# Node passes by pairs of blocks, merge addresses by fours, and a power on GpSimd for the inverse root

## The chip, the cores and the metric

The kernel runs on one core of one Trainium2 chip. The metric is the device time of one execution in microseconds. The median of three runs of the kernel before is 5537.09 us.

## The reference

A graph of 6250 nodes (rows of 256 numbers) and 100000 edges, sorted by target. What is computed, cut to what matters:

```python
def _L0_gnn_ref(x, ...):                       # x: the rows after a first layernorm
    h = x @ w_in + b_in
    for l in range(2):
        xn = _layernorm(h, ln1_g[l], ln1_b[l])
        q, k, v = xn @ wq[l] + bq[l], ...      # 8 heads of 32
        # attention over the edges that end at a node, and over the node itself
        agg = segment_sum(softmax(q[dst] . k[src] * scale) * v[src], dst)
        h = h + agg @ wo[l] + ...
        xn2 = _layernorm(h, ln2_g[l], ln2_b[l])
        h = h + gelu(xn2 @ w1[l] + b1[l]) @ w2[l] + b2[l]      # 256 -> 1024 -> 256
    return h
x = x + _L0_gnn_ref(_layernorm(x), ...)
n = _layernorm(x)
gate = n @ wr + br                              # one number a row
y = (gelu(n @ w1 + b1) @ w2 + b2) * gate        # kept for the 3124 rows of the largest gates
x = x + n + where(selected, y, 0)
```

All of it is in float32.

## The kernel before

The nodes lie in 49 blocks of 128 rows (the last has 106). One program runs through phases, each closed by a barrier of all engines: `plan_steps` sorts the edges into steps and writes tables to HBM; then `node_pass("first")`; then, for each of two layers, `edge_pass` (the gathers and sums over the edges), `merge_ends` (adds what lies at the ends of tiles of edges) and another `node_pass` ("middle", then "last"); then `select_and_store`. The change touches the node passes and `merge_ends`, and with them the sizes of some tables.

**Node passes.** A turn handles one block at a time. `WEAVES` writes out by hand the order of the stages within a turn, and every engine goes through the same list: a stage of the block that has just begun ("new"), of the one begun a turn earlier ("old"), of the one before that ("older"). Two lanes of buffers alternate. `blocks_of` peels the first turns and the last ones off and runs the rest in a hardware loop, two turns an iteration. Every engine takes its instructions strictly in this order and waits on semaphores that count the steps of the other engines (`RoleProgress`).

- "first", per turn: `norm_in` (layernorm on DVE, transposes on PE, a copy on ACT), `project` (PE) and `project_in` (DVE), `norm_q`, `qkv` (PE, 768 columns), `qkv_out` (DVE, with the products of each node with itself).
- "middle", per turn: `merge` (three DVE operations on sums and values), `turn_agg`, `attend` and `attended`, `norm_ff`, the two halves of the feed-forward layer's first product (`ffn_1`, `ffn_1b`, eight chunks of 128 hidden columns, gelu on ACT), `ffn_2` and `ffn_out`, `norm_q`, `qkv`, `qkv_out`.
- "last" has `norm_out`, `out_1`, `out_1b`, `out_2`, `gate` and `y_out` (the second feed-forward layer) in place of the attention's projections.

The layernorm (`norm`, lines 1404 to 1423) is a chain on DVE: statistics, moments, variance plus epsilon, minus half of it, then a first guess of the inverse root from the bits of the variance (two integer operations), three newton steps of two operations each, and at the end one operation over the 256 columns. Each step waits for the one before. Nothing of it runs on another engine; POOL (GpSimd) only issues the weight loads at the start of a node pass.

The transposed rows and the projections share one PSUM tile of a lane, the hidden columns have one tile of 1024 columns for each lane (`ph`), and `last` has one more for each lane (`sums`).

**merge_ends.** 61 merges, in bodies of four: DVE makes four one-hot matrices, then loads four addresses of the accumulator from SBUF into registers one by one (`value_load`, line 1052), PE loads its own four addresses likewise (line 1094) and does a product for each, and DVE adds each product to its place in `acc`, in order.

## Time and profile before

| | |
|---|---|
| median of three runs | 5537.09 us (5527.41 to 5552.84) |
| the profiled execution | 5588.87 us, its span 5587.2 us |
| mean granted TensorE clock | 0.883 of full speed |
| PE, PE weight loads | 74%, 51% of the span |
| DVE, ACT, POOL | 67%, 36%, 33% of the span |

The shares are means over phases with different limits: the two edge passes take some 3000 us of the span, the three node passes 2165 us, the two runs of `merge_ends` some 270 us. A row of the trace gives the start of an instruction (or of a run of like ones) in us from the span's start, its length, the engine, the line of the kernel, and in brackets how long the engine had been idle and what ended that. A pitch is the distance of two starts.

### The profile page before, as it was taken

The numbers are of one execution on the slowest core, as the hardware profiler recorded it, in microseconds if no ns is written. First come the engines' busy times: TensorE is split into PE (matmuls) and PEld (weight loads), VectorE is DVE, ScalarE is ACT, GpSimd is POOL, SyncE is SP. The second block draws the span as 40 slices with busy tenths as digits, with TensorE's granted clock in tenths as the row PEclk, the third lists the DMA queues.
The fourth block names the chain that finished last, engine by engine and source line by source line (L and its number), as shares of the span: only waits on it lengthen the run. The fifth ranks groups of instructions, "written<-read, shape, count | busy, mean of one in ns | idle before, by whom it ended". The sixth has DMA issues, their size and how long they took to land. (4 is left out here: it accounts for less than half of the span.)

```text
span 5587.2 us, 98238 instructions
## 1 busy us (share of the span) xinstructions
PE 4112.1 (74%) x20040; PEld 2822.9 (51%) x20041; DVE 3757.3 (67%) x10283; ACT 1995.1 (36%) x5821; POOL 1822.2 (33%) x1734
## 2 busy tenths in 40 slices
PE   3666677877778755888885777777777847999994
PEld 1333344444444433666663444444444426888884
DVE  5887667777767764666665777777767745666665
ACT  0111344444444430222222444444444503444441
POOL 1000556656656520000004665665656500000000
PEclk8777789889989986999997898998989968999997
DMA  3111656656656521111114565565656401000001
GB/s 69 56 56 59 178 164 182 184 169 177 179 163 186 176 84 36 43 43 44 44 40 142 168 180 166 175 183 170 176 163 176 144 14 59 23 23 23 23 23 49
DMA packets 350247, 616.01 MB, mean 110 GB/s; under 512 B 109990, under 2 KB 201446, under 8 KB 350022
## 3 DMA queue, kind: packets, MB, share of 16 engines
q0 software_dynamic: 136960, 447.68, 27.0%
q1 hardware_dynamic: 213222, 167.60, 10.2%
q8 instruction: 25, 0.41, 0.0%
q14 instruction: 40, 0.33, 0.0%
HBM read 563.05 MB, written 52.83 MB: 110 GB/s over the span
## 5 line engine op out<-in xcount | busy, mean ns | idle before, releaser
L661 POOL DMA_INDIRECT edge_kv<-kv,edge_idx x1664 | 1777.8, 1068 | 2389.0 <-DMA edge_idx<-step_src 1246.2
L840 PE MATMUL edge_sums<-edge_kv,edge_sel 128*128 128x272 f32 x3328 | 1057.9, 444 | 622.6 <-ACT edge_sums L908 397.3
L907 ACT COPY acc<-edge_sums x1664 | 641.5, 385 | 1335.1 <-PE edge_sums L840 511.7
L840 PEld LDWEIGHTS edge_sums<-edge_kv,edge_sel 128*128 128x128 f32 x3328 | 620.7, 205 | 915.4 <-issue 819.7
L793 PE MATMUL edge_q<-qc,edge_spread 128*128 x3328 | 961.9, 415 | 134.1 <-DVE edge_kv L703 64.1
L793 PEld LDWEIGHTS edge_q<-qc,edge_spread 128*128 128x128 f32 x3328 | 633.8, 205 | 377.4 <-issue 297.2
L908 ACT COPY edge_sums<-edge_blank 128x272 f32 x1664 | 660.2, 397 | 2.6 <-issue 1.6
L703 DVE TENSOR_TENSOR edge_kv<-edge_kv,edge_q 128x512 f32<-128x512 f32 x832 | 557.6, 670 | 93.8 <-PE edge_q L793 63.8
L752 DVE TENSOR_TENSOR edge_kv<-edge_kv 128x512 f32<-128x512 f32 x832 | 565.5, 680 | 9.5 <-ACT edge_kv L897 9.2
L710 DVE TENSOR_REDUCE edge_score<-edge_kv 128x16 f32<-128x512 f32 x832 | 560.3, 673 | 0.2
L725 DVE TENSOR_TENSOR_SCAN edge_up<-edge_flags,edge_turned 64x128 f32<-64x128 f32 x208 | 85.6, 412 | 455.2 <-PE edge_turned L822 309.0
L746 DVE TENSOR_TENSOR edge_sel<-cols,edge_tab 128x256 f32<-128x256 f32 x832 | 342.3, 411 | 0.0
L851 PE MATMUL edge_end_sums<-edge_kv,edge_tab 128*2 128x272 f32 x3328 | 301.4, 438 | 0.0
L1720 POOL IOTA final_node_i<- 128x49 int32 x1 | 0.2, 171 | 893.3 <-ACTq L71 893.3
L1568 PE MATMUL middle_ph<-middle_xt,middle_w 128*128 128x128 f32 x1568 | 235.3, 313 | 44.0 <-ACT middle_xt L1639 44.0
L1568 PEld LDWEIGHTS middle_ph<-middle_xt,middle_w 128*128 128x128 f32 x1568 | 221.1, 225 | 55.7 <-ACT middle_xt L1639 55.7
L1592 PE MATMUL first_ph<-first_w_qkv,first_xt 128*128 128x512 f32 (+1 forms) x392 | 205.5, 686 | 44.0 <-ACT first_xt L1639 44.0
L1568 PE MATMUL last_ph<-last_xt,last_w 128*128 128x128 f32 x1568 | 197.9, 280 | 44.0 <-ACT last_xt L1639 44.0
L737 DVE TENSOR_TENSOR edge_below<-edge_score,edge_turned 128x64 f32<-128x64 f32 x208 | 45.0, 216 | 273.5 <-remote 194.4
L914 ACT COPY edge_ends<-edge_end_sums 128x272 f32<-128x272 f32 x416 | 161.1, 387 | 157.0 <-remote 103.3
L1568 PEld LDWEIGHTS last_ph<-last_xt,last_w 128*128 128x128 f32 x1568 | 184.5, 193 | 55.8 <-ACT last_xt L1639 55.8
L1568 PE MATMUL last_ph<-last_xt,last_f 128*128 128x128 f32 x1568 | 185.3, 277 | 0.5 <-ACT last_xt L1633 0.5
(348 smaller groups left out, 5263.0 us busy)
## 6 DMA issues: line engine op xcount, KB each, us to landing
edge_rel<-step_rel SPq DMA_DIRECT2D x208, 256.0 KB
edge_kv<-kv,edge_idx POOLq DMA_INDIRECT x1664
edge_flags<-step_flags SPq DMA_DIRECT2D x416, 32.0 KB
kv<-first_kv_out SPq DMA_DIRECT2D x49, 256.0 KB
kv<-middle_kv_out SPq DMA_DIRECT2D x49, 256.0 KB
end_rows<-edge_ends SPq DMA_DIRECT2D x416, 8.5 KB
h<-first_h SPq DMA_DIRECT2D x49, 128.0 KB
middle_h_in<-h SPq DMA_DIRECT2D x49, 128.0 KB
```

The source lines that it names most:

```text
L661: nc.gpsimd.indirect_dma_start(kv[:, turn[0], j, 0:KV], None, dram["kv"], bass.IndirectOffsetOnAxis(ap=idx[:, turn[0], j:j + 1], axis=0)). ...
L703: dve_p.tick(v.tensor_tensor(k_rows, k_rows, psq[m % QBUFS][:, :, :], ALU.mult), turn, f"product{m}")
L710: dve_p.tick(v.tensor_reduce(score[:, lane, 2 * m * H:2 * (m + 1) * H].rearrange("p (j h) -> p j h", h=H), k_rows.rearrange("p j (h d) -> ...
L746: dve_p.tick(v.tensor_tensor(sel[:, at:at + 2, :], bc(keep["cols"][:, :].unsqueeze(1), [P, 2, P]), bc(tab[:, turn[0], 2 * m:2 * m + 2, 0:1 ...
L752: dve_p.tick(v.tensor_tensor(values, values, bc(kv[:, turn[0], 2 * m:2 * m + 2, KV:KV + H].unsqueeze(3), [P, 2, H, DH]), ALU.mult), turn, ...
L793: mm = t.matmul(psq[m % QBUFS][:, j % 2, :], spread[:, turn[0] % 2, j * P:(j + 1) * P], qc[:, bass.ds(at[j % 2], D)], start=True, stop=True)
L840: pe_p.tick(t.matmul(psa[:, bass.ds(place[j % 2], QC)], sel[:, j, :], kv[:, turn[0], j, D:ROW], start=False, stop=True, skip_group_check=T ...
L851: mm = t.matmul(pse[32 * q:32 * q + 2, 0:QC], tab[:, turn[0], j, 2:4], kv[:, turn[0], j, D:ROW], start=True, stop=True)
L907: s.copy(acc[:, bass.ds(at, QC)], psa[:, bass.ds(bank, QC)])
L908: act_p.tick(s.copy(psa[:, bass.ds(spent, QC)], blank[:, :]), turn, f"acc{j}")
L1568: mm = t.matmul(ph[i][:, c * P:(c + 1) * P], w[:, half, c * P:(c + 1) * P], xt[:, i, half * P:(half + 1) * P], start=(half == 0), stop=(ha ...
L1592: mm = t.matmul(ph[i][:, at:at + n], xt[:, i, half * P:(half + 1) * P], w_qkv[:, half, at:at + n], start=(half == 0), stop=(half == 1))
```

## The change

A turn of a node pass handles two blocks (`W = 2`), so there are 25 turns for 50 blocks, the last of which holds no node. Element operations on DVE and copies on ACT take both blocks in one instruction where they can; statistics, moments, the closing operation of the norm, and the sums after `qkv` stay one for each block. PE's products on hidden columns take both blocks as 256 moving columns; the others are done for each block. The projections have a PSUM tile of their own for each lane (`pp`), and the hidden columns of all turns share the two tiles of `ph`, with waits (`banks_free`) on whoever read a bank last. In "last", `out_2` moves behind `ffn_2` and `attended`, and `y_out` behind `ffn_1`. Loads and stores on SP's queue take two blocks each.

In the norm the guess comes from POOL: an elementwise power with exponent -0.5 on 128x2 numbers, for which DVE waits, and then one newton step in three operations.

In `merge_ends`, each engine loads its four addresses with one load at the head of a body, without a check of their bounds, from a table that is stored in another layout (`eregs`).

```diff
+W = 2
+TURNS = -(-BLOCKS // W)
+NBLK = TURNS * W
...
             def body(turns):
+                places = values_of(nc, "DVE", eregs[0:1, 1, bass.ds(number(turns[0]) + EFIRST, len(turns))], BLOCKS * QC)
                 for turn in turns:
                     pe_p.wait_turn(dve, turn)
                     dve_p.tick(v.tensor_scalar(one_hot[:, turn[0], :], keep["cols"][:, 0:P], ...
-                places = [dve.value_load(eregs[0:1, bass.ds(number(turn), 1), 1:2], min_val=QC,
-                                         max_val=BLOCKS * QC) for turn in turns]
...
-                tiles = [pe.value_load(eregs[0:1, bass.ds(number(turn), 1), 0:1], min_val=0, max_val=(ETILES - 1) * QC)
-                         for turn in turns]
+                tiles = values_of(nc, "PE", eregs[0:1, 0, bass.ds(number(turns[0]) + EFIRST, len(turns))],
+                                  (ETILES - 1) * QC)
...
+            def do(turn, stage):
+                i = turn[0]
+                if stage in ("norm_in", "norm_q", "norm_ff", "norm_out"):
+                    tag = stage[5:]
+                    dve_p.wait(pool, turn, f"{tag}_var", beside=s_zero)
+                    pool_p.tick(nc.gpsimd.tensor_tensor(rs[:, i, :], var[:, i, :], power[:, :], ALU.pow),
+                                turn, f"{tag}_guess")
...
             def norm(turn, rows, tag):
                 i = turn[0]
-                dve_p.tick(v.bn_stats(out=st[:, i, :], in_=rows), turn, f"{tag}_stats")
-                dve_p.wait(dve, turn, f"{tag}_stats", beside=s_weights)
-                step(v.bn_aggr(out=mv[:, i, :], in_=st[:, i, :]), turn, f"{tag}_moments")
...
-                for n in range(NEWTON):
...
+                for w in range(W):
+                    dve_p.tick(v.bn_stats(out=st[:, i, w, :], in_=rows[:, w, :]), turn, f"{tag}_stats{w}")
+                dve_p.wait(dve, turn, f"{tag}_stats{W - 1}", beside=s_weights)
+                for w in range(W):
+                    dve_p.tick(v.bn_aggr(out=mv[:, i, w, :], in_=st[:, i, w, :]), turn, f"{tag}_moments{w}")
+                dve_p.wait(dve, turn, f"{tag}_moments{W - 1}", beside=s_weights)
+                dve_p.tick(v.tensor_scalar(var[:, i, :], mv[:, i, :, 1], EPS, None, ALU.add), turn, f"{tag}_var")
+                dve_p.tick(v.tensor_scalar(minus_half[:, i, :], mv[:, i, :, 1], EPS, -0.5, ALU.add, ALU.mult),
+                           turn, f"{tag}_minus_half")
+                pool_p.wait(dve, turn, f"{tag}_guess")
+                step(v.tensor_tensor(yy[:, i, :], rs[:, i, :], rs[:, i, :], ALU.mult), turn, f"{tag}_square")
+                step(v.tensor_tensor(yy[:, i, :], yy[:, i, :], minus_half[:, i, :], ALU.mult), turn, f"{tag}_scaled")
+                step(v.scalar_tensor_tensor(out=rs[:, i, :], in0=yy[:, i, :], scalar=1.5, in1=rs[:, i, :],
+                                            op0=ALU.add, op1=ALU.mult), turn, f"{tag}_newton")
+                for w in range(W):
+                    dve_p.tick(v.tensor_scalar(xn[:, i, w, :], rows[:, w, :], mv[:, i, w, 0:1], rs[:, i, w:w + 1],
+                                               ALU.subtract, ALU.mult), turn, f"{tag}_normed{w}")
+                dve_p.wait(dve, turn, f"{tag}_normed{W - 1}")
...
-                        mm = t.matmul(ph[i][:, c * P:(c + 1) * P], w[:, half, c * P:(c + 1) * P],
-                                      xt[:, i, half * P:(half + 1) * P], start=(half == 0), stop=(half == 1))
+                        mm = t.matmul(ph[bank // 2][:, at:at + W * P], mat[:, half, c * P:(c + 1) * P],
+                                      xt[:, i, half * W * P:(half + 1) * W * P], start=(half == 0), stop=(half == 1))
...
+            def banks_free(turn, bank, stage):
+                users = {"qkv": [(1, act_p, "gelu{}")] if kind == "middle" else [],
+                         "ffn": ([(-2, dve_p, "q{}")] if kind == "middle" else [(-2, act_p, "gelu_out{}")]),
+                         "out": [(1, act_p, "gelu{}")]}[stage]
...
+                if stage == "qkv" and kind == "first" and exists(later(turn, -1)):
+                    dve_p.wait(pe, later(turn, -1), f"q{bank // 2}")
```

## Rows read from the trace of the kernel before

**Rows 1.** Stages: us; busy us (instructions) of PE, PEld, DVE, ACT, POOL; clock, DMA, GB/s.
```profile
79.70:552.00 472.30, 309.25 (x784) 159.32 (x784) 375.10 (x1520) 58.98 (x148) 6.53 (x10) 0.77 0.17 58
2088.00:2181.00 93.00, 54.32 (x122) 34.59 (x122) 39.02 (x118) 0.00 (x0) 0.00 (x0) 0.64 0.00 0
2181.00:2969.00 788.00, 622.83 (x3234) 506.60 (x3234) 498.51 (x1826) 200.50 (x639) 11.02 (x16) 0.92 0.14 46
4613.00:5517.00 904.00, 795.76 (x5194) 723.10 (x5194) 530.18 (x2020) 411.59 (x1077) 9.92 (x14) 0.98 0.09 27
```

**Rows 2.** One instruction a turn: min/median/max ns, first and last start, in three passes.
```profile
L1450 DVE TENSOR_TENSOR first_kv_out<-first_ph,first_b_qkv x49: 690/692/692, 108.2 to 548.1; 128x512 f32<-128x512 f32 x49
...
L1450 DVE TENSOR_TENSOR middle_kv_out<-middle_ph,middle_b_qkv x49: 690/691/693, 2230.2 to 2964.8; 128x512 f32<-128x512 f32 x49
...
L1509 DVE TENSOR_SCALAR acc<-last_scratch,last_gate x49: 352/353/355, 4672.5 to 5515.7; 128x256 f32 x44, 128x256 f32<-128x256 f32 x5
```

**Rows 3.** Timeline of DVE in the first pass: start, length, line, operation.
```profile
89.32 0.43 DVE L1406 BATCH_NORM_STATS2 first_st<-first_x 128x6 f32<-128x256 f32 x1 [9.16 <-DMA first_b1n<-in_L_gnn_ln_b]
...
90.00 0.15 DVE L1410 TENSOR_SCALAR first_var<-first_mv 128x1 f32<-128x1 f32 x1
...
91.97 0.41 DVE L1423 TENSOR_SCALAR first_xn<-first_x,first_mv,first_rs 128x256 f32<-128x256 f32 x1
92.42 0.43 DVE L1406 BATCH_NORM_STATS2 first_st<-first_x 128x6 f32<-128x256 f32 x1
...
108.23 0.69 DVE L1450 TENSOR_TENSOR first_kv_out<-first_ph,first_b_qkv 128x512 f32<-128x512 f32 x1
108.84 0.41 DVE L1452 TENSOR_TENSOR qc<-first_ph,first_b_qkv 128x256 f32<-128x256 f32 x1
109.28 0.42 DVE L1453 TENSOR_TENSOR first_tmp<-qc,first_kv_out 128x256 f32<-128x256 f32 x1
```

**Rows 4.** Timeline of PE in the middle pass, one turn, and one later row.
```profile
2610.97 0.38 PE L1552 MATMUL middle_pt<-ident,middle_agg 128*128 128x128 f32 x2
2611.19 2.75 PE L1592 MATMUL middle_ph<-middle_w_qkv,middle_xt 128*128 128x512 f32 x8
2613.78 1.03 PE L1559 MATMUL middle_pt<-middle_w_o,middle_agg_x 128*128 128x256 f32 x4
2614.64 3.62 PE L1575 MATMUL middle_pt<-middle_w,middle_hid 128*128 128x256 f32 x16
2619.82 0.44 PE L1552 MATMUL middle_pt<-ident,middle_xn 128*128 128x128 f32 x2 [1.56 <-DVE middle_xn L1423]
2621.15 2.05 PE L1568 MATMUL middle_ph<-middle_xt,middle_w 128*128 128x128 f32 x16 [0.90 <-ACT middle_xt L1639]
...
2623.80 1.95 PE L1568 MATMUL middle_ph<-middle_xt,middle_w 128*128 128x128 f32 x16
...
2636.07 3.68 PE L1568 MATMUL middle_ph<-middle_xt,middle_w 128*128 128x128 f32 x16 [0.90 <-ACT middle_xt L1639]
```

**Rows 5.** DVE in a body of four merges; then its address loads.
```profile
2101.48 0.87 DVE L1049 TENSOR_SCALAR merge_one_hot<-cols,ecol 128x128 f32<-128x128 f32 x4
...
2105.15 0.44 DVE L1061 TENSOR_TENSOR acc<-acc,merge_banks 128x272 f32 x1 [2.80 <-issue]
...
2107.57 0.68 DVE L1049 TENSOR_SCALAR merge_one_hot<-cols,ecol 128x128 f32<-128x128 f32 x3
...
L1052 DVEq TENSOR_LOAD <-merge_eregs x122: 298/302/555, 2085.8 to 4609.5; - x122
```

**Rows 6.** Nearest rows to what is new: a load of four, POOL's instructions, 512 columns.
```profile
L470 ACTq TENSOR_LOAD <-edge_regs_a x1664: 16/307/700, 558.2 to 4474.8; - x185
...
L344 POOL IOTA plan_step_i<- 128x7 int32 x1 | 0.1, 133 | 0.8 <-ACTq L71 0.8
...
L661 POOL DMA_INDIRECT edge_kv<-kv,edge_idx x1664 | 1777.8, 1068 | 2389.0 <-DMA edge_idx<-step_src 1246.2 <-PE edge_end_sums L851 521.2 <-issue 420.3
...
L703 DVE TENSOR_TENSOR edge_kv<-edge_kv,edge_q x832: 650/674/690, 561.2 to 4454.8; 128x512 f32<-128x512 f32 x167
```

More of the change, by code:

```diff
@@ L390, in _ @@
             sp.wait_ge(s_v, at["erel"])
-            sp.dma_start(dram["eregs"], eregs_i[:, :]).then_inc(s_estore, 16)
+            with nc.allow_non_contiguous_dma(reason="one address of every pair of a tile and a block"):
+                sp.dma_start(dram["eregs"][:, EFIRST:EFIRST + P].rearrange("w p -> p w"), eregs_i[:, :])\
+                    .then_inc(s_estore, 16)
             sp.wait_ge(s_store, 16 * 8)
@@ L1119 @@
                ("old", "ffn_out"), ("old", "norm_q"), ("new", "ffn_1b")),
-    "last": (("new", "merge"), ("new", "turn_agg"), ("new", "h_b"), ("old", "h_b2"), ("older", "out_1"), ("older", "gate"), ("older", "out_1b"),
-             ("new", "attend"), ("older", "out_2"), ("old", "ffn_2"), ("new", "attended"),
-             ("new", "norm_ff"), ("older", "y_out"), ("new", "ffn_1"), ("old", "ffn_out"), ("old", "norm_out"),
-             ("new", "ffn_1b")),
+    "last": (("new", "merge"), ("new", "turn_agg"), ("new", "h_b"), ("old", "h_b2"), ("older", "out_1"),
+             ("older", "gate"), ("older", "out_1b"), ("new", "attend"), ("old", "ffn_2"), ("new", "attended"),
+             ("older", "out_2"), ("new", "norm_ff"), ("new", "ffn_1"), ("older", "y_out"), ("old", "ffn_out"),
+             ("old", "norm_out"), ("new", "ffn_1b")),
 }
@@ L1247, in node_pass @@
         s_zero = sem("zero")
+        s_power = sem("power")
+        s_blank = sem("blank")
         s_x = [sem(f"x{i}") for i in range(2)]
@@ L1281, in node_pass @@
         }
+        pool_steps = {stage: [f"{stage[5:]}_guess"] for stage in ("norm_in", "norm_q", "norm_ff", "norm_out")}
+        pool_p = RoleProgress(nc, ctx, f"{kind}_pool", weave, pool_steps)
         dve_p = RoleProgress(nc, ctx, f"{kind}_dve", weave, dve_steps)
@@ L1368, in one @@
                 if exists(later(turn, 1)):
-                    load(later(turn, 1), first=b is not None and b < 1, rows=LAST if b == BLOCKS - 2 else P)
+                    load(later(turn, 1), first=b is not None and b < 1, final=b == TURNS - 2)
                 if kind != "last":
@@ L1489, in do @@
                         dve_p.wait(dve, turn, "h_x")
[L1490 removed]
+                        step(v.tensor_tensor(ti, hi, prod, ALU.add), turn, "ffn")
                     else:
@@ L1561, in project, with hidden @@
+            def project(turn, turned, mat, name):
+                for w in range(W):
+                    for half in range(2):
+                        mm = t.matmul(pp[turn[0]][:, w * D:(w + 1) * D], rows_t(turned, half, w), mat[:, half, :],
+                                      start=(half == 0), stop=(half == 1))
                 pe_p.tick(mm, turn, name)
-            def hidden(turn, w, name, bank):
+            def hidden(turn, mat, name, bank):
                 i = turn[0]
-                for c in range(bank * BANK, (bank + 1) * BANK):
+                for c in (2 * bank, 2 * bank + 1):
+                    at = (c % BANK) * W * P
```

322 lines of the change are left out of this document (171 added, 151 removed).

## The prediction

> **What bounds the kernel now.** I began with the busy times by stage, because the change touches only stages with different limits. In the first node pass DVE is busy for 375 of 472 us, in the middle pass PE for 623 of 788, in the last pass PE for 796 of 904, and in a merge loop neither is busy for much more than half of 93 us [rows 1]. The two edge passes, some 3000 us of the span, are not touched.
>
> Then one instruction that comes once a turn gives each pass its mean turn, as (last start less first) / 48: first (548.1 - 108.2) / 48 = 9.16 us, middle (2964.8 - 2230.2) / 48 = 15.30, last (5515.7 - 4672.5) / 48 = 17.57 [rows 2]. What of a stage is not 49 turns is its head (weights, factors) and the drain: 472.3 - 449 = 23.5, 788 - 750 = 38, 904 - 861 = 43 us.
>
> The timelines say why a turn is that long. In the first pass DVE runs with next to no gap: one norm takes 92.42 - 89.32 = 3.10 us, of which 91.97 - 90.00 = 1.97 us are the chain of ten tiny operations (0.2 us each, whatever their width), and two of them with the sums on 256 and 512 columns fill the turn [rows 3]. In the middle pass PE has the work, but it stops for 1.56 us before the transposes of `norm_ff`, because DVE has the norm behind `qkv_out`, and for 0.90 us until ACT has moved them out. In every other turn the stop is followed by a first half of `ffn_1` that takes 3.68 instead of 2.05 us, at a lowered clock [rows 4]; the mean clock of that stage is 0.92, of the first pass 0.77, of the last 0.98 [rows 1]. In a body of four merges DVE makes its one-hots (0.87 us), then idles 2.80 us with no other engine to wait for, while it loads four addresses (0.30 us a load, the rest registers and checks), then adds four times; the body takes 2107.57 - 2101.48 = 6.09 us [rows 5].
>
> **The change part by part.** The unit prices. An instruction on DVE without a wait behind it starts its successor 0.08 us before its end (0.61 pitch of 0.69), one with a wait some 0.04 us after it [rows 3]. At 512 columns an operation takes 0.67 us against 0.42 at 256 [rows 3, 6], so two blocks in one instruction cost about 0.71 where they cost 0.91.
>
> *The power on POOL.* No row shows one. POOL's smallest instruction on a few columns takes 0.13 us, and the one that its software works out element by element (128 gather descriptors) 1.07 us [rows 6]. A power is evaluated by software too, and two hand-overs (DVE to POOL and back) come on top, so I put the round trip, from the variance to the guess, at 0.8 us, nearer the upper row; 0.13 and 1.07 stay as its ends. All of it is exposed: DVE waits in order, and behind the wait stand the rest of the norm and every later DVE stage, for which PE waits. POOL's own queue is short: its weight loads (10 to 16, under 12 us busy) are issued before the first norm, and the gathers lie in other phases [rows 1]. The Trainium skill, GPSIMD Engine Reference, section 3.1, speaks against the move: ordinary elementwise work takes about twice as long on GpSimd as on VectorE. By that rule 0.15 us becomes 0.3, and as an estimate the round trip would be near 0.4 us with the hand-overs, some 0.4 us less a norm than I take.
>
> *A norm of two blocks.* Statistics and moments 0.68 for one block, plus 0.35 and 0.1 for the second; variance and minus half 0.15; round trip 0.8; three short operations 0.6; two closings 0.33 + 0.45. Sum 3.5 us, against 2 x 3.10. The Trainium skill, VectorE: DVE Perf Modes, section "The DRAIN you can't avoid", says that the next operation waits for the pipe to drain with or without a semaphore between. The rows disagree (0.61 after 0.69); by the rule the pairs without a wait would cost 0.1 us more each, some 0.6 us a turn of the first pass.
>
> *First pass.* DVE a turn: two norms 7.0; `project_in` 0.71; `qkv_out` 2 x (0.61 + 0.36) + 0.08 + 2 x 0.71 = 3.45; loop and registers 0.55, as now (9.16 less the parts, 8.6). Sum 11.7 us for two blocks. But PE comes close: warm, `qkv` 2 x 2.59, `project` 2 x 0.86 and two sets of four transposes at 0.66 are 8.2 us [rows 4]; at the stage's clock, 0.77, 10.7; plus two stops for ACT's copies, which I put at 1.05 us each now that they are twice as wide (0.90 before; up to 1.8). That is 12.8, and I take it. Its ends: 10.4 (DVE with a round trip of 0.13) and 18.5 (PE always at half speed). 25 x 12.8 = 320, plus the 23.5, plus a drain longer by the difference of a turn, 3.6: 347 us, **-125**.
>
> *Middle pass.* PE a turn: transposes 0.45, `qkv` 5.2, `attend` 1.7, `ffn_2` 2 x 3.45, `norm_ff`'s transposes 0.7, the stop for ACT 1.1, `ffn_1` and `ffn_1b` together 6.9 (16 products on 256 columns; the same shape and number as two `ffn_2`; four times 1.8 now), `norm_q`'s transposes 0.5, rest 0.5. Sum 24.0 us against 2 x 15.30. The 1.56 us stop goes: DVE gets `qkv`'s first half at 3.1 of the turn, and needs 2 x 0.97 and its second wait (to 6.7), 1.4 for the products with itself and 0.2, `attended` 0.75, the norm 3.5 = 12.7, while PE has `qkv`, `attend` and `ffn_2` until 14.3. What is late next is `norm_q`, done at 14.3 + 0.75 + 3.55 = 18.6, while PE asks for it at 19.6. So here the power is covered with 1.0 to 1.6 us to spare; beyond that it costs two round trips a turn. Without the long stop I expect no lowered clock. Ends: 23.4 (no rest) and 27.2 (two lowered halves of `ffn_1` a turn, 2 x 1.6). 25 x 24 = 600, plus 38, plus 9: 647 us, **-141**.
>
> *Last pass.* PE was full already. Per turn 0.45, `out_1` and `out_1b` 6.9, `attend` 1.7, `ffn_2` and `out_2` 13.8, transposes 0.7 and 0.5, stop 1.1, `ffn_1` 6.9, and a new wait: behind `out_2` DVE has `y_out` 1.6, `ffn_out` 0.75 and `norm_out` 3.6, ready 6.0 us after `out_2`, while PE comes to those transposes at 0.7 + 1.1 + 3.45 = 5.2. So 0.8 is lost. With 0.25 for the rest 33.1 us against 35.1, times 25 for 50 blocks: 828 + 43 + 15 = 886, **-18**. The blank block eats half of what the turn saves.
>
> *Merges.* The 2.80 us become one load of four, 0.31 as on ACT [rows 6] plus registers, say 0.5. DVE's own body would be 6.09 - 2.3 = 3.8; but PE, busy 54.3 us in 15.25 bodies, that is 3.6 a body at a clock of 0.64 [rows 1], now stands between the first one-hot and the last add: 0.4 + 3.6 + 0.45 = 4.45. I take 4.3, between 3.8 and 6.09 (PE or the load as slow as now). 1.8 x 15.25 bodies x 2 layers: **-55**.
>
> *The rest.* SP issues half as many loads and stores of twice the size, a turn ahead of their use; behind `store_h`, which waits for `ffn`, stands the load for two turns on, with some 25 us in hand. The table of addresses leaves as 4-byte pieces, about +1 us, and one more memset. The edge passes read the same layout: 0.
>
> Sum: -125 - 141 - 18 - 55 + 1 = -338 us against the profiled execution's 5588.9 (span 5587.2 and 1.7 around it). That execution is 0.9% above the median 5537.1, so I scale: 5537.1 x (1 - 338 / 5588.9) = 5202 us.
>
> **The rivals.** *The first pass falls to PE at a low clock* (15 to 18.5 us a turn). For it: clock 0.77 there, and PE still stops twice a turn. Against: it is busier than now (two blocks in 12.8 instead of 18.3 us). It costs 55 to 140 us: 5257 to 5340.
>
> *POOL's power is slow*, a round trip of 2 to 3 us. With x the excess over 0.8, 50x in the first pass, 25x in the last, and in the middle 50x less its cover: 90 to 165 us, so 5290 to 5365. No row excludes it; the gather's 1.07 us speaks against.
>
> *The other side*: the same mechanism far worse. The power and three short operations stand for eight of 0.2 us, and from 50x + 25x + (50x - 150) = 338, x = 3.9, a round trip above 4.7 us makes the kernel slower; at 5.5 us it would be 5637.
>
> *The merges gain nothing*, because PE at half speed or the load paces the body: 5257. *More comes back* (power near 0.3, the first pass on DVE's 10.4 to 11, merges at 3.8): 5090 to 5120.
>
> **How the numbers follow.** The forecast 0.65 (its own range 5140 to 5260), the low clock 0.12, a slow power 0.10, a power above 4.7 us 0.04, merges unchanged 0.05, more gain 0.04. Half a per cent, 28 us, is about what a measurement here can tell from no change; nothing but the power, slow to just the point, ends within it. So faster 0.94, same 0.02, slower 0.04. The range 5110 to 5310 holds the forecast, the merges, half of the low clock and half of "more", and leaves out the slow powers: 0.8.
>
> **What the profile would show.** Stages of about 347, 647 and 886 us; DVE's wait for POOL 0.8 us a norm, 150 times; the middle pass without a PE stop for DVE ahead of `norm_ff`, its clock near 0.98; in the last pass a PE stop of some 0.8 us ahead of `norm_out`'s transposes; merge bodies of 4.3 us. It is wrong if POOL's row is over 1.5 us, if the first pass's clock falls below 0.7, or if PE waits in the middle pass for a bank of `ph` that a gelu still reads.

## The result, and the profile after

The changed kernel took 5191.76 us (median of 10 runs, 5159.58 to 5206.97) beside 5556.35 us for the kernel before (10 runs, 5527.41 to 5622.11, the three of the table above among them). The ratio is 0.9333, with a 95% interval of 0.9303 to 0.9364. The forecast of 5202 us on a median of 5537.1 was a ratio of 0.9395. So the change gave 6.7% where 6.05% was foretold, and the profile says which terms were off.

The profiled execution of the changed kernel took 5184.78 us (span 5182.9). This table has the length of each stage, in us, cut at the first instruction of DVE in each, for the two kernels and all experiments. "before again" is the kernel before, run a second time.

```
kernel                    plan first  edge merge middle  edge merge  last final   span
before                    79.7 472.7 1497.2 131.8 787.3 1511.8 133.2 903.5 70.0 5587.2
before again              80.5 472.0 1494.6 132.4 785.0 1521.0 133.2 904.3 70.1 5593.1
after                     84.4 318.1 1476.5 116.4 631.6 1498.3 113.5 873.7 70.4 5182.9
merges alone              85.0 473.3 1479.0 115.5 784.8 1486.7 109.7 907.1 70.1 5511.2
power alone               79.0 413.7 1486.5 131.7 718.6 1483.8 131.8 874.4 70.3 5389.8
pairs without the power   84.8 359.8 1483.2 111.4 637.2 1504.9 111.4 895.7 70.1 5258.5
power five times          84.8 445.7 1534.7 111.7 718.7 1521.4 111.1 974.5 70.4 5573.0
y_out behind              85.7 317.9 1493.7 114.4 633.3 1521.1 110.0 844.0 70.0 5190.1
both norms parted         85.1 341.1 1528.1 113.9 633.1 1532.2 109.0 875.8 70.3 5288.6
parted + last order       83.7 341.5 1538.2 113.4 630.9 1524.9 109.7 812.0 70.2 5224.5
last order                85.8 318.9 1493.6 113.4 631.7 1526.1 110.5 811.0 70.1 5161.1
warm merges               84.5 318.6 1520.0 107.7 631.5 1502.1 104.7 875.0 70.5 5214.6
norm_in parted            83.9 299.9 1493.7 111.8 632.4 1515.8 109.9 873.8 70.1 5191.3
all three                 85.0 300.5 1476.5 105.7 632.3 1505.6 103.6 811.2 70.1 5090.5
```

From before to after the span loses 404.3 us: first pass 154.6, middle 155.7, last 29.8, merges 15.4 + 19.7, edge passes 20.7 + 13.5, while planning grows by 4.7 and the end by 0.4. The edge passes scatter from one execution to the next by more than that (1476 to 1538 and 1484 to 1532 us in the table, for a pass that no kernel here touches), so I take their 34 us for scatter. Without them 370.1 us are left, which is 0.0662 of 5588.9 and a ratio of 0.934.

The first view of the kernel after is that of its stages, and answers to [rows 1]: us; busy us (instructions) of PE, PEld, DVE, ACT, POOL; clock, DMA share, GB/s. The stages are the first pass, a merge, the middle pass and the last.

```profile
84.40:402.50 318.10, 232.72 (x800) 140.73 (x800) 224.30 (x726) 41.46 (x76) 41.17 (x61) 0.91 0.26 87
1879.00:1995.40 116.40, 58.44 (x174) 38.10 (x174) 64.44 (x145) 1.59 (x1) 0.00 (x0) 0.65 0.05 16
1995.40:2627.00 631.60, 565.41 (x2500) 451.98 (x2500) 332.87 (x886) 146.56 (x327) 45.65 (x67) 0.97 0.17 58
4238.80:5112.50 873.70, 786.60 (x3700) 678.44 (x3700) 350.74 (x962) 282.48 (x549) 44.70 (x66) 0.97 0.09 28
```

In the first pass DVE's work fell from 375 to 224 us, and PE's from 309 to 233 with hardly a change in what it computes: the granted clock rose from 0.77 to 0.91. In the middle pass PE's 623 us became 565.

The second view has one instruction a turn of two blocks, as [rows 2] had for one block, and the power of POOL (min/median/max ns, first and last start), all of the kernel after.

```profile
L1488 DVE TENSOR_TENSOR first_tmp<-qc,first_kv_out x25: 691/692/693, 120.2 to 398.8; 128x512 f32<-128x512 f32 x25
L1488 DVE TENSOR_TENSOR middle_tmp<-qc,middle_kv_out x25: 691/692/693, 2063.9 to 2623.3; 128x512 f32<-128x512 f32 x25
L1542 DVE TENSOR_TENSOR last_scratch<-last_pp,last_f_b x25: 690/692/692, 4329.3 to 5109.9; 128x512 f32<-128x512 f32 x25
...
L1419 POOL TENSOR_TENSOR first_rs<-first_var,first_power x50: 688/690/726, 96.5 to 387.3; 128x2 f32<-128x2 f32 x50
```

The mean turns are (398.8 - 120.2) / 24 = 11.61 us, (2623.3 - 2063.9) / 24 = 23.31 and (5109.9 - 4329.3) / 24 = 32.53, where 12.8, 24.0 and 33.1 were foretold. These means count the last two turns, in which the pipeline runs empty and which are short (8.01 and 6.97 us in the first pass, 30.39 and 23.06 in the last). With 25 turns that weighs: the turns before them take 12.07, 23.43 and 33.07 us. One power takes 0.69 us.

The third view is the timeline of one norm of two blocks in the first pass after (start, length, engine, line; in brackets the idle time before and its releaser), beside the norm of one block in [rows 3].

```profile
95.11 0.75 DVE L1436 BATCH_NORM_STATS2 first_st<-first_x 128x6 f32<-128x256 f32 x2 [9.80 <-DMA first_b1n<-in_L_gnn_ln_b]
95.90 0.25 DVE L1439 BATCH_NORM_AGGREGATE first_mv<-first_st 128x2 f32<-128x6 f32 x2
96.19 0.17 DVE L1442 TENSOR_SCALAR first_var<-first_mv 128x2 f32<-128x2 f32 x1
96.26 0.16 DVE L1443 TENSOR_SCALAR first_minus_half<-first_mv 128x2 f32<-128x2 f32 x1
96.51 0.73 POOL L1419 TENSOR_TENSOR first_rs<-first_var,first_power 128x2 f32<-128x2 f32 x1 [5.50 <-DVE first_minus_half L1443]
97.27 0.16 DVE L1446 TENSOR_TENSOR first_yy<-first_rs 128x2 f32<-128x2 f32 x1 [0.84 <-POOL first_rs L1419]
...
98.63 0.75 DVE L1436 BATCH_NORM_STATS2 first_st<-first_x 128x6 f32<-128x256 f32 x2
```

DVE stands still for 0.84 us here and for 0.80 in most later norms; the norm takes 98.63 - 95.11 = 3.52 us, against the 3.5 of the forecast and 2 x 3.10 before.

In the middle pass PE has one stop a turn left, that for ACT's copy, and in the last one more. The next rows are PE's timeline after, of one middle turn and of a part of a last turn, and answer to [rows 4].

```profile
2328.96 0.60 PE L1594 MATMUL middle_pt<-ident,middle_xn 128*128 128x128 f32 x4
2330.67 3.72 PE L1616 MATMUL middle_ph<-middle_xt,middle_w 128*128 128x256 f32 x16 [1.11 <-ACT middle_xt L1709]
2334.23 0.60 PE L1594 MATMUL middle_pt<-ident,middle_xn 128*128 128x128 f32 x4
2334.67 3.62 PE L1616 MATMUL middle_ph<-middle_xt,middle_w 128*128 128x256 f32 x16
2338.12 0.60 PE L1594 MATMUL middle_pt<-ident,middle_agg 128*128 128x128 f32 x4
2338.56 5.33 PE L1658 MATMUL middle_ph<-middle_w_qkv,middle_xt 128*128 128x512 f32 x16
...
4726.92 3.72 PE L1616 MATMUL last_ph<-last_xt,last_w 128*128 128x256 f32 x16 [1.11 <-ACT last_xt L1709]
4731.44 0.66 PE L1594 MATMUL last_pt<-ident,last_xn 128*128 128x128 f32 x4 [0.80 <-DVE last_xn L1451]
```

The stop of 1.56 us ahead of `norm_ff`'s transposes and the 3.68 us halves of `ffn_1` are gone from the middle pass, but for its first and last turns. The new stop of the last pass is there, at the 0.80 us that was foretold.

Last, DVE in two merge bodies after, for [rows 5].

```profile
1949.15 0.88 DVE L1059 TENSOR_SCALAR merge_one_hot<-cols,ecol 128x128 f32<-128x128 f32 x4 [0.61 <-issue]
1949.57 3.24 PE L1108 MATMUL merge_banks<-merge_rows,merge_one_hot 128*128 x8 [2.35 <-DVE merge_one_hot L1059]
...
1953.99 0.87 DVE L1059 TENSOR_SCALAR merge_one_hot<-cols,ecol 128x128 f32<-128x128 f32 x4 [0.61 <-issue]
1954.41 3.99 PE L1108 MATMUL merge_banks<-merge_rows,merge_one_hot 128*128 x8 [1.60 <-DVE merge_one_hot L1059]
1955.92 0.44 DVE L1069 TENSOR_TENSOR acc<-acc,merge_banks 128x272 f32 x1 [1.06 <-PE merge_banks L1108]
...
1958.53 0.44 DVE L1069 TENSOR_TENSOR acc<-acc,merge_banks 128x272 f32 x1 [0.47 <-PE merge_banks L1108]
1959.58 0.88 DVE L1059 TENSOR_SCALAR merge_one_hot<-cols,ecol 128x128 f32<-128x128 f32 x4 [0.61 <-issue]
```

The 2.80 us of address loads are down to 0.61. They stand ahead of the one-hots, so nothing covers them. The same eight matmul records take 3.99 us in this body and 2.10 in others, and DVE waits for them. In the first run of merges the bodies between the first full one-hots and the last have a mean of (1990.10 - 1922.90) / 13 = 5.17 us, from 4.45 to 5.76; in the second run it is (4232.77 - 4170.43) / 13 = 4.80, from 4.21 to 5.50.

### The profile page after: what moved, and what is told of

The parts are those of the page before. It is cut to its first block and busy times, and to the rows that moved or that the text cites. A ratio compares the mean times of both kernels' runs of the same rounds, so it can differ in the third digit from the quotient of the medians.

```text
span 5182.9 us, 84744 instructions
## 1 busy us (share of the span) xinstructions
PE 3951.5 (76%) x17828; PEld 2696.1 (52%) x17829; DVE 3263.3 (63%) x7493; ACT 1794.2 (35%) x4909; POOL 1942.7 (37%) x1887
## 3 DMA queue, kind: packets, MB, share of 16 engines
q0 software_dynamic: 136960, 447.68, 29.1%
## 5 line engine op out<-in xcount | busy, mean ns | idle before, releaser
L1419 POOL TENSOR_TENSOR last_rs<-last_var,last_power 128x2 f32<-128x2 f32 x50 | 34.6, 691 | 807.3 <-DVE last_minus_half L1443 807.3
L1419 POOL TENSOR_TENSOR middle_rs<-middle_var,middle_power 128x2 f32<-128x2 f32 x50 | 34.6, 691 | 569.7 <-DVE middle_minus_half L1443 569.7
L1616 PE MATMUL middle_ph<-middle_xt,middle_w 128*128 128x256 f32 x800 | 184.9, 385 | 28.6 <-ACT middle_xt L1709 28.6
L1616 PE MATMUL last_ph<-last_xt,last_w 128*128 128x256 f32 x800 | 185.3, 385 | 27.8 <-ACT last_xt L1709 27.8
L1616 PE MATMUL last_ph<-last_xt,last_f 128*128 128x256 f32 x800 | 178.5, 382 | 0.7 <-ACT last_xt L1703 0.7
L1542 DVE TENSOR_TENSOR last_scratch<-last_pp,last_f_b 128x512 f32<-128x512 f32 x25 | 17.3, 692 | 256.2 <-PE last_pp L1626 256.2
L1616 PEld LDWEIGHTS middle_ph<-middle_xt,middle_w 128*128 128x128 f32 x800 | 149.3, 191 | 53.2 <-ACT middle_xt L1709 20.4
```

Source lines behind the costliest of these rows:

```text
L1616: mm = t.matmul(ph[bank // 2][:, at:at + W * P], mat[:, half, c * P:(c + 1) * P], xt[:, i, half * W * P:(half + 1) * W * P], start=(half = ...
```

## The experiments

The theory: the norm's chain on DVE and its reach into PE's stops set the passes; the power costs 0.8 us of DVE a norm, and the pairs pay it once for two blocks. The rivals: the power is dear but hidden, the first pass is PE's at its lowered clock, the merges are PE's.

**The parts.** The first kernel is the one before, again, to see what repeats.

> The kernel before once more, for the scatter of its stages. If the edge passes scatter, they differ here by 10 us or more from 1497 and 1512 us; if they don't, they are within 3 us, and the 34 us belong to the change. The node passes and merges should repeat within 2 us in either case.

It took 5594.79 us in one run. All stages but the edge passes repeat within 2.3 us, so I take a node pass that moves by 5 us or more to have moved. The edge passes came to 1494.6 and 1521.0 us, 2.6 less and 9.2 more, which lies between the two bars set for them and settles nothing. The kernels with the merges alone and with the power alone say more: both keep the tables for 49 blocks, and their edge passes take 1479 to 1487 us, together no longer than those of the changed kernel.

The merges alone: the kernel before with one load of four addresses on each engine and the table stored by columns.

```diff
-                places = [dve.value_load(eregs[0:1, bass.ds(number(turn), 1), 1:2], ...) for turn in turns]
+                places = values_of(nc, "DVE", eregs[0:1, 1, bass.ds(number(turns[0]) + EFIRST, len(turns))], ...)
```

> The kernel before with the merge addresses by fours alone. Theory: the two runs of merges take 15 to 20 us less each (a body of four 4.8 us instead of 6.1), planning 4 us more because of the 4-byte pieces of the address table, everything else as before: some 31 us less in all, a ratio near 0.994. The edge passes: if the 34 us that they were shorter by in the changed kernel are scatter between executions, they lie anywhere between 1475 and 1515 us here; if they come from the tables for 50 blocks, they stay at 1495 to 1515 us, since this kernel has 49.

It took 5523.91 us, a ratio of 0.9949 (0.9922 to 0.9976). The merges gave 16.3 and 23.5 us, planning cost 5.3, and the node passes stayed. The gain of the merges is their own, and it is less than the forecast's 55.

The power alone: the kernel before, one block a turn, with POOL's power and one newton step in place of the guess and three steps.

```diff
-                for n in range(NEWTON):
-                    step(v.scalar_tensor_tensor(out=yy[:, i, :], ... f"{tag}_square{n}")
-                    step(v.scalar_tensor_tensor(out=rs[:, i, :], ... f"{tag}_newton{n}")
+                pool_p.wait(dve, turn, f"{tag}_guess")
+                step(v.scalar_tensor_tensor(out=yy[:, i, :], ... f"{tag}_square")
+                step(v.scalar_tensor_tensor(out=rs[:, i, :], ... f"{tag}_newton")
```

> The kernel before with the power on POOL and one newton step, still one block a turn. Theory (the gain of the change lies in the pairs, and the power shortens a chain of about 2.0 us from the variance to the closing operation to about 1.4): first pass -55 us (two norms a turn on DVE, which sets it), middle -27 to -45 (the PE stops ahead of the norms' transposes shrink), last up to -27; together -100 to -125, a ratio of 0.978 to 0.982. Rival (the power is most of the gain): -250 us or more. Rival (the hand-over eats what the operations save): 0.

It took 5399.43 us, a ratio of 0.9734 (0.9686 to 0.9782): more than I expected. First and last pass came within 4 us of what was expected (59.0 and 29.1 us), but the middle gave 68.7. PE's timeline in its middle pass, where the stop before `norm_ff` was 1.56 us before, shows why:

```profile
2415.79 0.44 PE L1563 MATMUL middle_pt<-ident,middle_xn 128*128 128x128 f32 x2 [1.19 <-DVE middle_xn L1434]
2417.13 2.05 PE L1579 MATMUL middle_ph<-middle_xt,middle_w 128*128 128x128 f32 x16 [0.90 <-ACT middle_xt L1650]
```

The stop shrank to 1.0 to 1.2 us, and the stops ahead of `norm_q`'s transposes went. Over the whole pass PE's stops ahead of the two norms' transposes fell from 93.8 to 56.4 us. The half of `ffn_1` behind them takes 2.05 us in 43 of 49 turns, where it took up to 3.68 in about every other one before [rows 4], and all products of `ffn_1` together fell from 235.5 to 204.9 us. These 37.4 and 30.6 us are 68.0 of the 68.7. The stage's clock is 0.96 instead of 0.92. I had priced the stops (27 to 45 us) and not the clock that comes back with them.

The pairs without the power: the changed kernel with the guess by bits and three newton steps on DVE.

> The changed kernel with the guess from the bits and three newton steps of three operations on DVE, no power on POOL. Theory: the chain of a norm of two blocks grows from 1.6 to about 2.25 us; first pass +33 us (DVE sets it, 50 norms), middle 0 (covered by PE's work), last +16 (the wait ahead of the transposes of the last norm, 25 times): +49 us on the changed kernel, a ratio to before near 0.942. Rival (the power carries the gain): +150 us or more. Rival (PE sets the first pass): first pass +0 to +10.

It took 5250.9 us, a ratio of 0.9455 (0.9415 to 0.9495). Against the changed kernel its first pass is 41.7 us longer, the middle 5.6, the last 22.0, each 6 to 9 us more than I had put. A norm of two blocks takes 4.29 us instead of 3.52 in its timeline, 0.77 more where 0.65 was put, so 2 x 0.77 x 25 = 38.5 us are the chain itself in the first pass. In the middle pass the chain lies behind PE's work almost wholly, as foretold. Pairs alone are the larger half: 113 us of the first pass and 150 of the middle, while the power alone gave 59 and 69. In the middle pass the two gains are mostly the same one (the stop ahead of `norm_ff`), and whichever comes first takes it.

**The price of the wait.** The changed kernel with five powers for one; the four more go to a tile that nothing reads.

```diff
+                    for n in range(4):
+                        nc.gpsimd.tensor_tensor(spare[:, n, :], var[:, i, :], power[:, :], ALU.pow)
                     pool_p.tick(nc.gpsimd.tensor_tensor(rs[:, i, :], var[:, i, :], power[:, :], ALU.pow), ...
```

> The changed kernel with four more powers on POOL, into a tile that nobody reads, ahead of each power that is used: a round trip longer by x = 2.2 to 2.8 us. Theory (DVE sets the first pass, PE's products cover about 1 to 1.6 us a norm in the middle pass, one norm a turn is exposed in the last): first pass +50x = 110 to 140 us, last +25x = 55 to 70, middle 0 to +40; in all +165 to +250 on the changed kernel. Rival (PE sets the first pass): less than +50 there. Rival (nothing is covered in the middle pass): +110 to +140 there too.

It took 5564.27 us beside 5612.01 us for the kernel before on that chip, a ratio of 0.9907 (0.9873 to 0.9942). DVE's wait rose from 0.80 to 3.41 us, by x = 2.61, and the stages by 127.6, 87.1 and 100.8 us. The first is close to 50x = 130.5, so there the round trip is exposed almost whole. The middle and the last cost more than I had put, and PE's timelines in both say where:

```profile
2418.00 0.66 PE L1598 MATMUL middle_pt<-ident,middle_xn 128*128 128x128 f32 x4 [1.31 <-DVE middle_xn L1455]
2419.84 5.30 PE L1620 MATMUL middle_ph<-middle_xt,middle_w 128*128 128x256 f32 x16 [1.19 <-ACT middle_xt L1713]
...
5002.44 0.66 PE L1598 MATMUL last_pt<-ident,last_xn 128*128 128x128 f32 x4 [3.41 <-DVE last_xn L1455]
5002.94 5.30 PE L1620 MATMUL last_ph<-last_xt,last_w 128*128 128x256 f32 x16
```

In this turn of the middle pass the stop ahead of `norm_ff` is 1.31 us, so 2.61 - 1.31 = 1.3 us were covered, within the 1.0 to 1.6 of the forecast. Behind it 16 products take 5.30 instead of 3.6 to 3.7 us: the clock falls (0.92 over the stage, and 0.94 over the last pass, where the changed kernel has 0.97 in both). In the middle pass that holds for about half of the turns, in six of them with 6.7 us; in the last pass for most. Over the whole middle pass PE's stops ahead of the two norms' transposes rose from 8.6 to 60.5 us and the products of `ffn_1` from 185.1 to 212.6: 79 of the 87 us. In the last pass the stops rose from 27.5 to 94.1 and the products from 185.4 to 217.1: 98 of the 101. So the "other side" rival was closer than it looked: 2.6 us more of POOL's time cost 316 us in the node passes and left a gain of 0.9%, where the prediction's terms with a cover of 1.3 us a norm (50x + 25x + 50x - 25 x 2 x 1.3) give 261. The 59 us more in the products of `ffn_1` are about the difference.

**The last pass.** `y_out` moved behind `norm_out`, so that DVE has the norm sooner:

```diff
-             ("older", "out_2"), ("new", "norm_ff"), ("new", "ffn_1"), ("older", "y_out"), ("old", "ffn_out"),
-             ("old", "norm_out"), ("new", "ffn_1b")),
+             ("older", "out_2"), ("new", "norm_ff"), ("new", "ffn_1"), ("old", "ffn_out"),
+             ("old", "norm_out"), ("older", "y_out"), ("new", "ffn_1b")),
```

> The changed kernel, in the last pass DVE's stage y_out moved behind the last norm. Theory (the PE stop of 0.80 us ahead of that norm's transposes is y_out's 1.7 us standing in front of it): the stop goes, 25 x 0.8 = 20 us less in the last pass, nothing else changes. Rival (DVE then comes late with the next turn's merge, or the stop only moves): last pass within 5 us.

It took 5203.92 us, a ratio of 0.9285 (0.9237 to 0.9332), and the last pass 844.0 us, 29.7 less. The stop is gone from PE's timeline, and two sets of `norm_ff`'s transposes lie 32.05 us apart instead of 33.07, which is some 22 us over the turns at full length. The rest is at the end of the pass: the last two of the 25 operations of L1542 lie 15.12 us apart instead of 23.06. So the stop was real, and an order of stages could remove it.

One step further: `norm_ff` ahead of `out_2` as well, so that `out_2` runs while ACT copies the transposes.

```diff
-             ("older", "out_2"), ("new", "norm_ff"), ("new", "ffn_1"), ("old", "ffn_out"),
+             ("new", "norm_ff"), ("older", "out_2"), ("new", "ffn_1"), ("old", "ffn_out"),
```

> The changed kernel with the order of the last pass alone moved: norm_ff stands ahead of out_2, and y_out behind norm_out. Theory: with norm_ff ahead, PE's hidden layers follow their transposes while out_2 covers ACT's copy, and the stop of 0.80 us ahead of norm_out's transposes goes too, with the lowered clock after it: the last pass falls from 874 us to 812 (the stage that the kernel with both moved orders showed), the first pass stays at 318, the sum is 62 us under the changed kernel, ratio to the kernel before some 0.92. Rival 1: the last pass of that kernel gained by something its first pass did; then the last stage falls only to 844, as with y_out moved alone. Rival 2: the first pass too moves with code placement, by more than 5 us.

It took 5162.84 us, a ratio of 0.9188 (0.9149 to 0.9227), and the last pass 811.0 us. PE's timeline in its last pass:

```profile
4761.61 0.60 PE L1594 MATMUL last_pt<-ident,last_xn 128*128 128x128 f32 x4
4762.05 7.07 PE L1626 MATMUL last_pp<-last_f,last_hid 128*128 128x256 f32 x32
4768.96 3.62 PE L1616 MATMUL last_ph<-last_xt,last_w 128*128 128x256 f32 x16
4772.41 0.60 PE L1594 MATMUL last_pt<-ident,last_xn 128*128 128x128 f32 x4
...
4792.28 0.60 PE L1594 MATMUL last_pt<-ident,last_xn 128*128 128x128 f32 x4
```

No bracket is left: PE goes from product to product, and a turn at full length is 4792.28 - 4761.61 = 30.67 us of work alone.

**The first pass.** DVE waits for POOL twice a turn there. Both norms parted: the sums and the power ahead, another stage between, the newton step and the scaling behind it.

```diff
-    "first": (("older", "qkv"), ("new", "norm_in"), ("new", "project"), ("old", "project_in"),
-              ("old", "norm_q"), ("older", "qkv_out")),
+    "first": (("older", "qkv"), ("new", "guess_in"), ("old", "project_in"), ("new", "norm_in"), ("new", "project"),
+              ("old", "guess_q"), ("older", "qkv_out"), ("old", "norm_q")),
```

> The changed kernel, in the first pass each norm split into two stages, with project_in or qkv_out between the variance and the wait for POOL, so that DVE works while POOL does. Theory (DVE sets the first pass at 11.6 us a turn, 1.5 of it waiting for POOL): 10.2 to 10.6 us a turn, 25 to 35 us less. Rival (PE is next to it: its products, its stops for ACT and its clock give about 11 us): less than 15 us.

My theory failed here. It took 5280.8 us, a ratio of 0.9409 (0.9367 to 0.9451), and the first pass is 23 us longer, not 25 to 35 shorter. DVE hardly waits for POOL any more; it waits for PE, as its rows and PE's show:

```profile
258.07 0.69 DVE L1500 TENSOR_TENSOR first_kv_out<-first_ph,first_b_qkv 128x512 f32<-128x512 f32 x1 [1.25 <-PE first_ph L1674]
...
262.20 0.66 PE L1610 MATMUL first_pt<-ident,first_xn 128*128 128x128 f32 x4 [1.06 <-DVE first_xn L1463]
264.05 7.07 PE L1674 MATMUL first_ph<-first_w_qkv,first_xt 128*128 128x512 f32 x16 [1.19 <-ACT first_xt L1725]
...
271.16 0.69 DVE L1500 TENSOR_TENSOR first_kv_out<-first_ph,first_b_qkv 128x512 f32<-128x512 f32 x1 [1.56 <-PE first_ph L1674]
```

`norm_q`'s scaling now stands behind `qkv_out`, which waits for PE's `qkv`; and the next `qkv` waits for that scaling. That closes a loop: the turn runs from one second `kv_out` (258.07) through `norm_q`, its transposes, ACT and `qkv` to the next (271.16), 13.09 us. So do two of three turns, and the third takes 11.45. `qkv` runs at a lowered clock in them (7.07 instead of 5.42 us); that happens in 16 of 25 turns here and in 10 of 25 in the changed kernel, and the stage's clock is 0.87 instead of 0.91. PE has just stopped for 1.06 and 1.19 us before it, as the brackets show.

The same with the last pass's new order was meant as the best version:

> The split norms of the first pass together with another order in the last: norm_ff ahead of out_2 and y_out behind the last norm, so that the transposes of norm_ff and ACT's copies lie ahead of out_2's products. Theory: last pass -0.8 and -1.1 us a turn, 25 x 1.9 = 48 us less, with the first pass's 25 to 35: 73 to 83 us less than the changed kernel, a ratio to before near 0.92. Rival (the last pass is then bound by DVE or by ACT's gelu): less than 25 us in the last pass.

It took 5208.85 us, a ratio of 0.9281 (0.9247 to 0.9315): the last pass came to 812.0 us, 61.7 less where 48 were expected, and the first pass lost the same 23 us.

If the loop through `norm_q` is the cause, parting `norm_in` alone must gain.

```diff
-    "first": (("older", "qkv"), ("new", "norm_in"), ("new", "project"), ("old", "project_in"),
+    "first": (("older", "qkv"), ("new", "guess_in"), ("old", "project_in"), ("new", "norm_in"), ("new", "project"),
               ("old", "norm_q"), ("older", "qkv_out")),
```

> The changed kernel with one of the first pass's two norms parted: the sums, variance and power of norm_in go ahead of project_in, its closing newton step and scaling behind it; norm_q stays whole. The order of the other passes is unchanged. Theory (DVE's own sum bounds the first pass of the changed kernel, and the pass with both norms parted lost since norm_q's closing came behind qkv_out and so held PE's q_t back): DVE's wait of 0.80 us for norm_in's power falls to 0.0 to 0.3, the turn goes from 11.6 us to 10.9 to 11.1, the first pass from 318 us to 300 to 306. Rival 1 (PE's own chain of q_t, ACT, qkv already stands within a few tenths of DVE's sum, and DVE waits for kv_out instead): 314 to 322 us. Rival 2 (parting any norm lets PE stop longer and lowers its clock): 330 us or more, as with both parted.

It took 5209.28 us, a ratio of 0.9314 (0.9261 to 0.9368), and the first pass 299.9 us, 18.2 less; the whole run is not told apart from the changed kernel's, the stage is. The stage (without its head and end) and two waits:

```profile
100.00:384.00 284.00, 218.41 (x796) 133.58 (x796) 219.13 (x710) 40.88 (x76) 33.31 (x49) 0.98 0.26 90
```

```profile
258.42 0.16 DVE L1455 TENSOR_TENSOR first_yy<-first_rs 128x2 f32<-128x2 f32 x1 [0.29 <-POOL first_rs L1423]
...
262.02 0.16 DVE L1455 TENSOR_TENSOR first_yy<-first_rs 128x2 f32<-128x2 f32 x1 [0.80 <-POOL first_rs L1423]
```

`norm_in` waits 0.29 us or not at all, `norm_q` still 0.80. PE stops for less, and over the whole stage its clock is 0.96, not 0.91; each `qkv` takes 5.42 us. So DVE set the first pass of the changed kernel, and PE was near enough that one more wait in its way turned the gain into a loss.

**The merges.** Six idle products on PE behind each four:

```diff
+                for n in range(6):
+                    t.matmul(banks[:, 3 * BANKED:3 * BANKED + P], ident[:, :], ident[:, :], start=True, stop=True)
```

> The changed kernel with six products of 128x128 by 128x128 more on PE behind each four merge products, into banks that nothing reads: work is added, nothing is left out. Theory: a merge body of 4.80 us is 4.3 us at TensorE's full clock (products 0.53 us apart, as in the bodies that last 4.24) and more where the clock is lowered (products 0.90 apart); PE stops some 2 us a body, and with the stop filled the clock stays up: mean body 4.2 to 4.4, each merge stage 6 to 9 us shorter (116 and 113 to about 108 and 106) though PE does more. Rival: PE's work as such bounds the body: six more products add 1.3 us at the full clock and 2.6 at half of it to PE's 2.1 to 4.0 of a body, and the body grows to 5.4 to 6.6 us, the stages by 8 to 25 us.

The merges took 107.7 and 104.7 us, 8.7 and 8.8 less than in the changed kernel, with more work on PE. But the changed kernel's own merges are the longest of nine kernels with the same merges, which scatter: 111.4 to 116.4 us in the first run of merges and 109.0 to 113.5 in the second, at clocks of 0.63 to 0.74. Against the means of these, 113.5 and 110.5, the gain is 5.8 us each. Both lie below all nine, and so do the 105.7 and 103.6 of the last kernel below. The whole run, 5216.72 us, was taken once, and its edge passes are 47 us longer than the changed kernel's, so it says nothing; the stages do. (The body of 4.80 us in the expectation divides 67.2 us by 14 instead of 13; by 13 it is 5.17.) Bodies of the first run of merges:

```profile
1990.31 0.88 DVE L1059 TENSOR_SCALAR merge_one_hot<-cols,ecol 128x128 f32<-128x128 f32 x4 [0.61 <-issue]
1990.73 2.10 PE L1108 MATMUL merge_banks<-merge_rows,merge_one_hot 128*128 x8 [1.01 <-DVE merge_one_hot L1059]
1991.70 0.44 DVE L1069 TENSOR_TENSOR acc<-acc,merge_banks 128x272 f32 x1 [0.51 <-PE merge_banks L1108]
...
1992.66 1.50 PE L1111 MATMUL merge_banks<-ident 128*128 128x128 f32 x12
...
1994.76 0.88 DVE L1059 TENSOR_SCALAR merge_one_hot<-cols,ecol 128x128 f32<-128x128 f32 x4 [0.61 <-issue]
```

```profile
1923.00:2031.00 108.00, 63.40 (x366) 52.82 (x366) 64.65 (x145) 1.59 (x1) 0.01 (x1) 0.82 0.05 17
```

The products take 2.10 us in each body, the clock of the stage is 0.82 instead of 0.65, and the bodies are 4.48 us in the mean (4.22 in the second run of merges). So PE's lowered clock held the merges of the changed kernel up, not PE's work.

**All three together.** The last order, `norm_in` parted, and the warm merges:

> The three edits that gained, put together: the last pass in the order with norm_ff ahead of out_2 and y_out behind norm_out, norm_in alone parted in the first pass, and six products more on PE behind each four of the merges. Theory (the three lie in different stages and don't touch each other): first pass 300 us, merges 107 and 104, middle 632, last 811; against the changed kernel 18, 17 and 62 us less, together 97 us or 0.0175 of the kernel before, so a ratio of 0.915 by the changed kernel's 0.9333, and 0.910 to 0.918. Rival: the gains overlap or a stage shifts with code placement; then 0.920 or more and a stage that departs by over 5 us from the numbers above.

It took 5090.3 us beside 5561.3, a ratio of 0.9152 (0.9117 to 0.9186). Its stages are those of the single edits to within 2 us. This is the best version found.

## Why the prediction was right, and where it missed

The time fell within the range and close to the forecast, by the mechanism that it gave in the middle and the last pass; in the first it had the wrong engine. By profiled stages the sum was -338 and is -370 without the edge passes. That it came so close is in part luck: the node passes gave 56 us more than foretold, and the merges and planning 24 us less.

**The round trip of the power**, put at 0.8 us: DVE waits 0.73 to 0.84. A norm of two blocks came to 3.52, put at 3.5. By the Trainium skill's factor of two between the engines (GPSIMD Engine Reference, section 3.1) the prediction's estimate was 0.4 us. The trace has 0.69 us on POOL alone, some four times a short operation on DVE of 0.16.

**The first pass**, -125 foretold, -154.6 measured. The step that failed is the choice of PE's 12.8 us over DVE's 11.7 as the turn. DVE sets it: turns of 12.46 and 11.72 us alternate, 12.07 in the mean, so DVE's sum was 3% short. (The 11.61 above, closer still, is lowered by the two short turns at the end.) PE's term was mis-sized since it took the old clock, 0.77, for the new stage; it was granted 0.91. (12.8 - 12.07) x 25 = 18 us of the 30 are the turn. The rest is the head and the drain: 318.1 - 25 x 12.07 = 16 us, where the sum had 23.5 + 3.6. That PE was the near second was right: with both norms parted a loop through PE became the bound. By the rule that the prediction took from the Trainium skill, VectorE: DVE Perf Modes, "The DRAIN you can't avoid", its estimate of DVE's turn would have been 12.3 us. The same section also says that a next operation that is not held starts earlier. DVE's rows in the first pass after agree with that: the second operation starts 0.60 us after the first, which takes 0.69.

```profile
249.53 0.69 DVE L1484 TENSOR_TENSOR first_kv_out<-first_ph,first_b_qkv 128x512 f32<-128x512 f32 x1
250.13 0.41 DVE L1486 TENSOR_TENSOR qc<-first_ph,first_b_qkv 128x256 f32 x1
...
261.99 0.69 DVE L1484 TENSOR_TENSOR first_kv_out<-first_ph,first_b_qkv 128x512 f32<-128x512 f32 x1
...
273.71 0.69 DVE L1484 TENSOR_TENSOR first_kv_out<-first_ph,first_b_qkv 128x512 f32<-128x512 f32 x1
```

**The middle pass**, -141 foretold, -155.7 measured. The turn at full length is 23.4, not 24.0 us: the 0.5 us "rest" does not exist, and PE's rows add up without it (transposes 0.43, `qkv` 5.16, `attend` 1.72, `ffn_2` 6.91, `norm_ff` with ACT 1.71, `ffn_1` 3.56 and 3.46, `norm_q` 0.43: 23.4). The stop went, the clock rose to 0.97, and the turn with five powers that is shown above covered 1.3 us of the wait.

**The last pass**, -18 foretold, -29.8 measured; the stop is there, with 0.80 us in the row shown above. The turn was right: 33.07 us at full length, 33.1 foretold. Mis-sized are the head and the drain: 873.7 - 25 x 33.07 = 47 us, where the sum had 43 + 15. I had made the drain longer by the growth of a whole turn, but the last two turns are short.

**The merges**, -55 foretold, -35.1 measured. Mis-sized is the body: 4.3 us taken, 5.17 measured in the first run of merges and 4.80 in the second. (0.87 + 0.50) x 13 = 18 us are most of the 20 that are missing. The address load is nearly as short as foretold (0.61 us, 0.5 put), and what stands next is PE at its lowered clock. But the sum for that path, 0.4 + 3.6 + 0.45 = 4.45, left the load out: it stands ahead of the one-hots and adds its 0.61 us, which gives 5.06. The body of the rows above is 0.42 + 3.99 + 0.13 + 0.44 + 0.61 = 5.59.

**Planning**, +1 foretold, +4.7 measured. DVE's first instruction behind planning, in the kernel after:

```profile
83.95 0.28 DVE L1578 MEMSET acc<- 128x272 f32 x1 [7.47 <-PEq L80]
```

It waits for 7.47 us, where that wait was 3.25; the kernel with the power alone keeps the old table and has the old length (79.0), the kernel with the merges alone has the new one (85.0). So the store of the table in its new layout costs 4.2 us more, and not 1. That the 4-byte pieces are the reason is not shown by a run of its own.

**The rivals.** A low clock in the first pass did not come about (0.91). The slow power was refuted by its 0.69 us; five of them show that the other side was real, and nearer than the 4.7 us given. One reason is that a stop of PE also costs its clock. The other is in the prediction's sums: the 4.7 us rest on a cover of 150 us in the middle pass, 3 us a norm, and the 90 to 165 us of the slow power are 75x, with the middle pass wholly covered, while its own timeline gave a cover of 1.0 to 1.6 us a norm. With 65 us of cover 125x - 65 = 338 gives x = 3.2, a round trip of 4.0 us. That the merges gain nothing did not come about either: they gave 35 us. "More comes back" held for the first pass in part.

## What to carry to other kernels

When a chain of tiny operations is halved on the engine that sets a stage, take the next engine's time at the clock it will have when it stops less, not at the one it has; a stop of TensorE costs its own length and, here, up to 3 us more in the products behind it (6.75 instead of 3.72 in the middle pass with five powers). A wait for another engine is cheapest where work that depends on neither side is put between the two halves, but look for a loop: work moved behind a wait for PE that PE's next step needs makes the turn longer. And after such a change read the order of stages again; here two of them moved gave 62 us, twice what the change itself gave in that pass. A mean over all turns counts the short ones at the end; with few turns, compare a sum with the turns before them.

## What the runs showed of the hardware

A power of 128x2 elements on POOL takes 0.69 us, whatever stage it is in; DVE sees 0.73 to 0.84 us of it. In the kernel with the power alone one of 128x1 takes 0.55 us. Four powers more of 128x2 made the wait 3.41, so they follow each other at 0.65 us.

TensorE's granted clock moved a stage more than I had expected without any change in its work: 233 us of PE at 0.91 became 220 at 0.96 in the first pass with `norm_in` parted. In the merges six idle products per body raised it from 0.65 to 0.82 and made the stage 4 to 9 us shorter, by which of the nine kernels it is compared with.

One load of four addresses costs DVE 0.61 us a body, where four single ones, each with a check of its bounds, cost 2.80. The store of the same 256 addresses in the other layout cost 4.2 us, once.
